# One ordered list of steps per engine and turn, with PSUM banks assigned anew

### What does this kernel compute?

```python
x = L0_attn_x                                   # (32, 256, 128) f32
h = layernorm(x)
q, k, v = silu(dwconv(h @ Wq)), silu(dwconv(h @ Wk)), silu(dwconv(h @ Wv))
q, k = normalise(rope(q)), normalise(rope(k))
beta, alpha = sigmoid(h @ bw + bb), exp(-exp(A_log) * softplus(h @ gkw + gkb + dt_bias))
for t in range(256):                            # per head, the state S is 64 x 64
    o[t] = q[t] @ S + D * dot(q[t], k[t]) * v[t]
    S = alpha[t] * (S - beta[t] * outer(k[t], k[t] @ S)) + beta[t] * outer(k[t], v[t])
x = x + (h @ Wg * silu(rmsnorm(o) * onorm)) @ Wo
y = layernorm(x)
h2 = layernorm(y) * ln1_g + ln1_b
y2 = y + softmax_attention(h2) @ fWo
m = layernorm(y2) * ln2_g + ln2_b
e = experts(m)                                  # gelu(m @ W1[e] + b1) @ W2[e] + b2, the best 2 of 8
x = x + y2 + top2(softmax(m @ Wg2)) . e
```

### What does the change do?

The spine and its milestones go. ORDER holds one list for each engine; an entry `alpha:5@1` is step 5 of `alpha` for the batch that began one turn ago. Every step of all streams is in the list, the heads, the rounds of the elimination and the two sequence halves included. A turn runs through the list; the number of turns stays 35. BANK gives each use of a PSUM bank a bank of its own choice out of all eight, whatever its stream. Two pieces of work change engine: the whole elimination is done by DVE, and the scaling of the four layer norms goes from DVE to ScalarE (ACT), with a small DVE instruction for the shift.

```diff
-LAG = {"front": -1, "V": 0, "back": 0, "attn": 1, "experts": 2}
-BACK_BANKS, CONV_BANK, MISC_BANK = 3, 3, 4
-SIDE = (
-    ("start", steps("front", ("stat", 0))),
-    (("head", 1), steps("attn", ("norm", 0)) + steps("experts", ("up", 0))),
...
-    (("block", 2), steps("V", ("turned", 0), ("v", 2), ("copy", 0)) + steps("attn", ("fqk", 0)) + steps("V",
-      ("turned", 1), ("v", 3), ("copy", 1), ("turned", 2)) + steps("attn", ("fv", 0)) + steps("V", ("copy", 2))),
...
+ORDER = {
...
+    "act": """
+        gelu:2@3 xln:0@0 gelu:3@3 osilu:0@2 osilu:1@2 vtap:0@1 yT:0@2 yT:1@2 yT:2@2 gelu:4@3 yT:3@2 vsilu:0@1 xT:0@0
+        diag:0@1 vtap:1@1 diag:1@1 diag:2@1 ln1:0@2 gate:0@0 gelu:5@3 vtap:2@1 ln2:0@2 diag:3@1 vcopy:0@1 gelu:6@3
...
+    "pe": """
+        down:0@3 alpha:5@1 kk:1@1 wT:0@3 kk:2@1 alpha:6@1 alpha:7@1 up:2@3 up:3@3 b2:0@3 alpha:8@1 kk:3@1 alpha:9@1
+        alpha:10@1 down:1@3 v:0@1 yT:0@2 yT:1@2 alpha:11@1 alpha:12@1 kk:4@1 yT:2@2 up:4@3 Wo:0@2 yT:3@2 alpha:13@1
...
+    "dve": """
+        norms:0@1 kk:0@1 alpha:3@1 stat:0@0 kk:1@1 alpha:4@1 GT:0@1 kk:2@1 kk:3@1 alpha:5@1 wT:0@3 shift:0@0 alpha:6@1
+        kk:4@1 alpha:7@1 alpha:8@1 moe:0@3 kk:5@1 kk:6@1 expert:0@3 alpha:9@1 y:0@2 alpha:10@1 y:1@2 kk:7@1 alpha:11@1
...
+        fac:3@1 fshift:1@2 v:2@1 blocks:0@1 expert:2@3 solve:0@1 solve:1@1 solve:2@1 solve:3@1 kT:0@1 fqk:0@2
+        solve:4@1 alphaT:0@0 solve:5@1 solve:6@1 fv:0@2 expert:3@3 solve:7@1 solve:8@1 solve:9@1 v:3@1 solve:10@1
...
+BANK = """
+    GT:0=6 KS:0=3 KS:1=1 QS:0=7 QS:1=5 S:0=1 Wo:0=0 alpha:0=2 alpha:1=0 alpha:2=3 alpha:3=7 alpha:4=1 alpha:5=2
...
-        def turns(eng, back, side):
+        def turns(eng, order, steps):
             def one(i):
...
+                for name, n, lag in order:
+                    index = batch(i, lag)
+                    if index is not None:
+                        steps[name](index, n)
...
-                for r in range(SPLIT, SB - 1):
-
-                    n, w, signalled = SB - 1 - r, r + 1 - SPLIT, 2 + 2 * (r - SPLIT)
-                    pool.wait_ge(p_blk.sem, p_blk.at(i, signalled))
-                    tmp_ = tmpp.rearrange("p a b -> p (a b)")[:, 0:n * w].rearrange("p (a b) -> p a b", a=n)
-                    g.tensor_tensor(tmp_, Eb[:, r + 1:, r:r + 1].to_broadcast([P, n, w]),
-                                    X[:, r:r + 1, SPLIT:r + 1].to_broadcast([P, n, w]), ALU.mult).then_inc(p_blk.sem, 1)
...
-                    n, w = SB - 1 - r, min(r + 1, SPLIT)
+            def eliminate(i, r):
+                n, w = SB - 1 - r, r + 1
+                dve.wait_ge(v_blk.sem, v_blk.at(i, 1 + 2 * r))
...
+                v.tensor_tensor(tmp_, Eb[:, r + 1:, r:r + 1].to_broadcast([P, n, w]),
+                                X[:, r:r + 1, 0:w].to_broadcast([P, n, w]), ALU.mult).then_inc(v_blk.sem, 1)
+                dve.wait_ge(v_blk.sem, v_blk.at(i, 2 + 2 * r))
+                v.tensor_tensor(X[:, r + 1:, 0:w], X[:, r + 1:, 0:w], tmp_, ALU.subtract).then_inc(v_blk.sem, 1)
...
-            def ln_apply(i, x_, mv_, rs, out_, sig, rsig, rk):
+            def ln_shift(i, mv_, rs, shift_, sig, rsig, rk):
                 dve.wait_ge(rsig.sem, rsig.at(i, rk))
-                for t in range(NT):
-                    v.tensor_scalar(out_[:, t, :], x_[:, t, :], mv_[:, t, 0:1], rs[:, t:t + 1], ALU.subtract,
-                                    ALU.mult).then_inc(sig.sem, 1)
+                v.scalar_tensor_tensor(shift_[:], mv_[:, :, 0], -1.0, rs[:], ALU.mult, ALU.mult).then_inc(sig.sem, 1)
...
+            def apply(out_, x_, rs, shift_, done):
+
+                for t in range(NT):
+                    ins = s.activation(out_[:, t, :], x_[:, t, :], ACT.Identity, bias=shift_[:, t:t + 1],
+                                       scale=rs[:, t:t + 1])
+                ins.then_inc(done.sem, 1)
```

More of the change, by code:

```diff
@@ L48 @@
 SB = 32
-SPLIT = 8
 GW = P + 1
@@ L104, in uses_of @@
[L104 to L137, removed]
@@ L140, in steps @@
[L140 to L148, removed]
@@ L149 @@
[L149 to L156, removed]
@@ new lines, with __init__, at, steps_of @@
+class Signal:
+    def __init__(self, sem, per):
+        self.sem, self.per = sem, per
+    def at(self, i, k):
+        if isinstance(i, tuple):
+            return i[0] * self.per + (k - i[1] * self.per)
+        return i * self.per + k
+def steps_of(text):
+    found = []
+    for word in text.split():
+        step, _, lag = word.partition("@")
+        name, _, n = step.partition(":")
+        found.append((name, int(n), int(lag)))
+    return found
+STEPS = {engine: steps_of(text) for engine, text in ORDER.items()}
@@ new lines @@
+BANK_OF = {}
+for word in BANK.split():
+    use, _, number = word.partition("=")
+    BANK_OF[use.partition(":")[0], int(use.partition(":")[2])] = int(number)
+TURNS = 1 + max(lag for found in STEPS.values() for _, _, lag in found)
+EMPTIED = {}
+for n in range(H):
+    EMPTIED["alpha", n] = "v_Gam", n + 1
+    EMPTIED["kk", n] = "v_NP", n + 1
+    EMPTIED["max", n] = "v_mx", n + 1
+    EMPTIED["st", n] = "a_pT", n + 1
+    EMPTIED["h1", n] = "a_h1", n + 1
+for n in range(NC):
+    EMPTIED["qk", n] = "v_conv", 6 * (n + 1)
+    EMPTIED["rep", n] = "a_QK6", 2 * n + 2
+    EMPTIED["y", n] = "v_moe", n + 2
@@ new lines @@
+for n in range(4):
+    EMPTIED["v", n] = "v_convV", 6 * (n + 1)
+    EMPTIED["vT", n] = "a_V", n + 1
+    EMPTIED["top", n] = "a_W", 4 * (n // 2) + n % 2 + 1
+    EMPTIED["cross", n] = "v_R", 4 * (n // 2) + n % 2 + 1
+    EMPTIED["low", n] = "a_W", 4 * (n // 2) + n % 2 + 3
+    EMPTIED["o", n] = "v_O", n + 1
+    EMPTIED["g", n] = "a_g", n + 1
+    EMPTIED["yT", n] = "a_yT", n + 1
+    EMPTIED["mrow", n] = "v_mrow", n + 1
+for n in range(2):
+    EMPTIED["kT", n] = "v_Kt", 5 + n
+    EMPTIED["join1", n] = "a_T1", n + 1
+    EMPTIED["join2", n] = "a_Z", n + 1
+    EMPTIED["KS", n] = "v_R", 3 + n
+    EMPTIED["QS", n] = "v_QS", n + 1
+    EMPTIED["pv", n] = "a_ctx9", n + 1
+    EMPTIED["ctx", n] = "v_ctx", 2 * n + 2
@@ new lines @@
+OPENS = {("kk", c): [("kk", 2 * c), ("kk", 2 * c + 1)] for c in range(NC)}
+OPENS.update({("sums", c): [("sums", 0)] * (c == 0) for c in range(NC)})
+OPENS.update({("Wo", t): [("Wo", 0)] * (t == 0) for t in range(NT)})
+OPENS.update({("pv", n): [("pv", n // 2)] * (n % 2 == 0) for n in range(4)})
+OPENS.update({("up", n): [("h1", n)] for n in range(2 * NE)})
+OPENS.update({("down", n): [("y", n)] for n in range(NE)})
+OPENS["sumsT", 0] = []
+FILLS = {("sumsT", 0): [("sums", 0)]}
+FILLS.update({("sums", c): [] for c in range(NC)})
@@ L215, in program, with opens, fills @@
+FILLS.update({("Wo", t): [("Wo", 0)] * (t == NT - 1) for t in range(NT)})
+FILLS.update({("pv", n): [] for n in range(4)})
+def opens(step):
+    return OPENS.get(step, [step])
+def fills(step):
+    return FILLS.get(step, opens(step))
+IN_TURN = [(use, lag) for name, n, lag in STEPS["pe"] for use in opens((name, n))]
+FILLED = [(use, lag) for name, n, lag in STEPS["pe"] for use in fills((name, n))]
 def program(nc, a, out):
     B = a["x"].shape[0]
+    FIRST, LAST = TURNS, B - 1
     signals = {}
@@ L266, in carry_waits, with bank @@
             eng.sem_inc(passed, 1)
[L268 to L290 removed]
+        def bank(name, n=0):
+            return banks[BANK_OF[name, n]]
@@ L684, in _, with number, load_gates_input @@
-            for i in range(-1, min(3, B + 2)):
-                one(i)
-            if B > 5:
-                with sp.Fori(3, B - 2) as i:
-                    one((i, 0))
-            for i in range(max(3, B - 2), B + 2):
-                one(i)
+            def number(i, ahead):
+                return i[0] + (ahead - i[1]) if isinstance(i, tuple) else i + ahead
+            def load_gates_input(i, n):
+                hold(xnT_ready.sem, xnT_ready.at(i, 1))
+                if prev(i) is not None:
+                    hold(*full_at(prev(i), "g", 3))
+                sp.dma_start(xnG[:], xnT[:]).then_inc(xnG_in.sem, 16)
@@ new lines, in load_second_half, with load_expert @@
+            def load_second_half(i, n):
+                hold(v_QK.sem, v_QK.at(i, NC))
+                if prev(i) is not None:
+                    hold(*full_at(prev(i), "QS", 1))
+                sp.dma_start(QK1[:], QK[:, 1]).then_inc(QK1_in.sem, 16)
+            def load_expert(m, e):
+                if e + 2 >= NE and m == B - 1:
+                    return
+                hold(*full_at(m, "h1", 2 * e + 1))
+                hold(*full_at(m, "y", e))
+                expert((e + 2) % NE)
@@ L828, in _ @@
+            turns(pool, STEPS["pool"], {
+                "rstd": root_x, "nrm": lengths, "X": unit, "Dv": direct, "R1": right_side, "QSadd": with_state,
+                "root": root, "norm": normalise, "frstd": root_ln, "xs": two_x, "vscale": scale_values, "dots": dots,
+                "cos": by_cos, "sin": by_sin})
         @block.scalar
@@ new lines, in first_tap_v @@
+            def first_tap_v(i, m):
+                act.wait_ge(*full_at(i, "v", m))
```

(197 more changed lines are left out.)

1657 lines of the change are left out of this document (685 added, 972 removed).

### What does the profiler show before the change?

The page is one execution under the profiler, slowest core; times in us unless marked ns, Lnnn a source line. Parts: engine busy times, 40 slices in busy tenths (PEclk is TensorE's granted clock), DMA queues, the critical chain, the costliest instruction groups (busy, mean ns, idle before and its releaser), DMA issues.

```text
span 7067.6 us, 126933 instructions
## 1 busy us (share of the span) xinstructions
PE 5137.7 (73%) x40448; PEld 3663.3 (52%) x40448; DVE 4870.4 (69%) x11585; ACT 3485.1 (49%) x5995; POOL 2615.7 (37%) x2957
## 2 busy tenths in 40 slices
PE   3677777777767777777777677777777777777776
PEld 2455555555545555555555455555455454555555
DVE  5667777667776677776677776677766777767752
ACT  2345554545554545545555545455444555455533
POOL 3444333344333444333443334343333433334420
PEclk6677877777877878777778778777777787777777
DMA  1000010000010100110000101000100001000001
GB/s 47 8 20 25 24 34 30 28 26 27 27 34 27 31 22 24 34 34 24 28 25 27 34 27 31 25 28 26 34 27 28 25 24 34 30 28 28 25 25 44
DMA packets 214675, 199.48 MB, mean 28 GB/s; under 512 B 13848, under 2 KB 176416, under 8 KB 209696
## 3 DMA queue, kind: packets, MB, share of 16 engines
q1 hardware_dynamic: 213920, 190.01, 8.9%
HBM read 148.02 MB, written 4.19 MB: 22 GB/s over the span
## 4 chain that ended last, share of the span: by engine, by line
PE 41%; issue 23%; DVE 19%; ACT 10%; POOL 6%; DVEq 1%; ACTq 0%; DMA 0%; SPq 0%; POOLq 0%
PE bank L1039 38%; DVE acc L1433 3%; PE bank L1043 3%; DVE NP L1575 3%; DVE tmpb L1602 2%; DVE mx L1684 2%; DVE Gam L1566 2%; ACT acc L854 2%; POOL fo L716 1%; ACT h L1026 1%; ACT L883 1%; POOL QK L816 1%; POOL nrm L728 1%; DVE Gam L1605 1%; ACT acc L877 1%
## 5 line engine op out<-in xcount | busy, mean ns | idle before, releaser
L1039 PE MATMUL bank<-QK 64*128 64x256 f32 (+1 forms) x4096 | 858.2, 427 | 628.9 <-DVE NP L1575 298.3
L1433 DVE SCALAR_TENSOR_TENSOR acc<-bank,conv_w,acc 128x255 f32<-128x255 f32 (+2 forms) x2304 | 931.8, 473 | 379.7 <-ACT acc L854 197.5
L1039 PEld LDWEIGHTS bank<-QK 64*128 64x128 f32 (+1 forms) x4096 | 358.1, 173 | 1059.4 <-issue 378.1
L1026 ACT ACTIVATE h<-bank,b 128x256 f32<-128x256 f32 x1024 | 415.8, 473 | 611.2 <-PE bank L1039 607.5
L854 ACT ACTIVATE acc<-bank,conv_b,conv_w 128x256 f32<-128x256 f32 x512 | 260.8, 559 | 868.6 <-PE bank L1039 716.3
L1039 PE MATMUL bank<-mT,W 128*128 128x256 f32 x2048 | 665.5, 483 | 24.4 <-DMA W<-in_W 22.6
L789 POOL TENSOR_TENSOR frstd<-fmv,neg_half 128x2 f32<-128x2 f32 x96 | 66.8, 696 | 1350.7 <-DVE fmv L1416 1350.7
L1039 PEld LDWEIGHTS bank<-mT,W 128*128 128x128 f32 x2048 | 502.2, 255 | 121.1 <-DMA W<-in_W 24.1
L1039 PE MATMUL bank<-W,h 128*128 128x128 f32 x4096 | 515.7, 280 | 55.4 <-DVE QK L1701 51.4
L810 POOL TENSOR_TENSOR sq<-acc 128x256 f32<-128x256 f32 x256 | 186.4, 728 | 973.7 <-ACT acc L860 973.7
L1039 PEld LDWEIGHTS bank<-W,h 128*128 128x128 f32 x4096 | 490.9, 194 | 105.6 <-DVE QK L1701 63.0
(11 more groups left out here) (227 smaller groups left out, 11769.9 us busy)
## 6 DMA issues: line engine op xcount, KB each, us to landing
W<-in_W SPq DMA_DIRECT2D x512, 256.0 KB, 2.9
QK<-QK SPq DMA_DIRECT2D x32, 1024.0 KB, 5.4
xin<-in_x SPq DMA_DIRECT2D x32, 128.0 KB, 2.2
x<-in_x SPq DMA_DIRECT2D x32, 128.0 KB, 2.2
xnG<-xnT SPq DMA_DIRECT2D x32, 128.0 KB, 2.0
out<-moe SPq DMA_DIRECT2D x32, 128.0 KB, 2.0
NP<-in_c_alpha_sel SPq DMA_DIRECT2D x1, 1024.0 KB, 5.0
Wqkv<-in_Wq SPq DMA_DIRECT2D x1, 512.0 KB, 6.1
```

The lines of the kernel that those rows point to most:

```text
L1026: ins = s.activation(h1[:, n % 2, f, :], ps[:, q, :], ACT.Gelu_apprx_tanh, bias=b1[:, n, f:f + 1])
L1039: return mm(out_, lhsT, rhs, start=first, stop=last)
L1433: v.scalar_tensor_tensor(acc[:, n % 2, m, j:T], ps[:, m, 0:T - j], conv_w[:, kind, c, PAD - j:KT - j], acc[:, n % 2, m, j:T], ALU.mult, AL ...
```

### What were the times without the change?

| what | value |
|---|---|
| median of three runs | 7063.38 us |
| the profiled execution's span | 7067.6 us |
| mean granted TensorE clock | 0.776 of full |
| ACT busy | 3485.1 us, 49% |
| POOL busy | 2615.7 us, 37% |
| chain that ended last: PE, issue, DVE, ACT, POOL | 41%, 23%, 19%, 10%, 6% |

### What was predicted before the run?

The prediction took no engine to bound the kernel, only waits from a coarse program order. 7063 us less 640 us of PE's idle time gave 6420 us, range 6000 to 6900; DVE's moved work did not enter the sum.

### Did it help?

The kernel now needs 9.1% less time.

The changed kernel takes 6427.57 us, the median of four runs (6396.31 to 6454.0), against 7065.78 us of the kernel before on the same chip: ratio 0.9092, with a 95% interval of 0.9063 to 0.9122. It is 638 us faster. The profiled execution is the slowest of the four, with a span of 6452.2 us. These are the page's lines of the changed kernel: span, busy time and share of each engine, and the chain that ended last by engine.

What follows compares the result with a forecast made beforehand.

Steps and rivals of the forecast that it cites:

- a third of PE's idle time: Whole kernel: of the 1929.9 us in which PE idles, about 640 us would go; the rest stays as waits, filling and draining.
- the term for DVE: DVE's busy time: 4870.4 us, less scalings moved to ACT, plus added elimination columns, would end near 4730 us.
- No engine is the limit; the order is: Whole kernel: PE is busy 5137.7 of 7067.6 us, DVE 4870.4; both idle at unfed steps though other batches' steps could run.
- DVE's three longest waits: DVE's waits summing to 845.5 us, each spread over dozens of occasions of a few us, were called signature of coarse interleaving.
- Scans and key products run ahead: Decay scans, key products and elimination rounds would run several steps ahead, free of fixed banks, acting on waits; no separate size.
- Too coarse an interleaving: Program order across all engines: DVE's waits, 845.5 us in three, were said to come from coarse order, not a missing resource.
- The elimination's added columns: Elimination on DVE: some 4600 more elements a turn at about 0.93 ns each, 4.3 us a turn, 137 us in all.
- The layer norms: Two layer-norm scalings, 4.41 and 4.34 us of DVE a turn, go to ACT: about 280 us over 32 batches.
- The other side: Fixed lists and shared banks stall unrelated work, 5 us net in each of 35 turns: about 7240 us; chance of slower 0.18.

### Why was the prediction right, and where it was not?

The prediction was 6420 us and the measured median is 6427.57. The direction and the main cause held. That the number came within 8 us is luck: its main term, a third of PE's idle time, was an estimate that no chain of waits stood behind, and the term for DVE was mis-sized.

**No engine is the limit; the order is.** This held for the order and the banks taken together. With the new lists and banks alone, layer norms and elimination put back on the engines of before, the kernel takes 6495.11 us against 7070.38 (ratio 0.9181): the order and the banks together are the main cause, worth 575 of the 638 us. The two moves of work alone, in the old order, gave 7080.6 us (ratio 1.0016), although DVE was busy for 108 us less. On top of the new order they bring the ratio from 0.9181 to 0.9092, some 63 us. Work taken off an engine paid here only with the new order.

**A third of PE's idle time, about 640 us, would go.** PE's idle time went from 1929.9 to 1341.9 us, 588 us or 30%, and its busy time fell by 27. The traces show what stands behind it. A turn is one batch's loop through the shared tile Gam (decay scans and key products of 16 heads, elimination, sequence, the turn's end), and over some 25 turns of each trace it fell from 215.0 to 196.6 us on average: 10.3 us in its end, 11.5 in the heads, 3.3 in the elimination, less 6.6 by which the sequence grew. By an estimate, most of that growth is TensorE's clock: in the turns compared, PE was busy for 12% longer in the sequence with 3% more matmuls, while the granted clock there fell from 0.85 to 0.74. In one turn of the old trace with 0.78 there, the sequence took 50.1 us instead of 47.6. The prediction had no term for it.

**DVE's three longest waits, of a few us each, are the sign of a coarse order.** Two of the three fit. The longest, for the convolution's tile from ACT, 325.2 us, was 32 stops of 10.2 us on average, so one long stop in each turn. With the new order it fell to 64.0 us in 63 stops.

**Scans and key products run ahead, freed from fixed banks.** Shown in part. Holding PE to two decay rows and one pair of key products ahead of DVE in the changed kernel gave 6582.87 us, 150 us of the gain lost, and the heads alone grew, by 4.0 us in the turn compared. Putting the first three decay scans of a batch behind the end of the turn again gave 6482.16 us, 49 us lost.

**Too coarse an interleaving, not a missing resource.** Two coarse moves in the old order fit this, without proving it. Hanging router and choice on the next turn's heads cut the turn's end from 24.2 to 12.0 us, lengthened the heads by 12.4 and left the time at 7071.31 us, unchanged. Moving four experts' steps from the heads to the elimination made it 7541.94 us: with one milestone for all engines, a consumer comes up right behind its producer on every engine, and DVE's wait for the experts rose from 247.8 to 672.5 us. In the new lists it is 41.3 us, while PE's wait for DVE's step at the experts rose from 1.1 to 104.6 us: each engine meets a step at its own place, and DVE now mostly comes to an expert after PE has done it. That the common milestone is the cause is read off the program; no run changed it alone. The Trainium skill says, in "PSUM — Partial Sum Buffer", Engine vs sequencer instructions, that the queues of ScalarE, VectorE and GpSimd are strictly first in, first out and that matmuls start and complete in program order. The trace agrees: those 672.5 us are 199 stops at the one line that adds up the experts, while rounds of another batch's elimination stood behind it in DVE's program.

**DVE would end near 4730 us.** This term missed: 4490.3. The elimination's added columns were priced at 137 us on top of the old total, and the two lines of the elimination went from 721.0 to 703.7 us instead. The price per element was about right (rounds of 192 and 256 elements take some 357 and 425 ns in the new trace, 1.06 ns an element against the 0.93 assumed); the total it was added to was not undisturbed. It held rounds that had run beside a busy POOL: in the old order the subtraction of the round with 120 elements took 1772 ns on average, the two instructions of the rounds with 112 elements 265 and 280 ns. In one turn the slow round lasted from 2932.66 to 2935.72 us, and POOL ran two multiplications from 2931.79 to 2935.59. With order and banks alone changed, the narrow rounds took 642.8 us; the added columns then cost 61 us more, and in the old order 60 (721.0 to 781.3). The layer norms went about as foreseen, by two omissions that nearly cancel: the sum took two of the four scalings, 280 us, but all four left DVE, 305.4 us, and 47.2 came back as shifts, a net 258. With order and banks alone changed, the same 11585 DVE instructions took 4612.7 us instead of 4870.4. The forecast of the time did not use this term, so the miss did not move it.

**The other side**, late evictions of shared banks stalling unrelated work at 5 us a turn, did show, but more was removed than they added. In the changed kernel PE waits for DVE to empty a bank that another stream is to use:

```profile
PE bank L1033 <- DVE Gam L1569: 131.4, 61, 3.6
...
PE bank L1033 <- DVE moe L1795: 104.6, 61, 3.0
```

Of the first wait, for decay scans, 67.8 us stand before the router and 54.7 before the experts; of the second, for the experts' sums, 77.9 us stand before products of the attention and 26.7 before a convolution. None of these takes the data of what it waits for. The four are 227 us, 7.1 a turn; before, PE waited 1.1 us for the experts' sums and 187.4 us for decay scans, all of it within their own stream. What this rival had wrong is the balance: PE's wait for the key products' reader alone fell from 298.3 to 15.3 us, and its idle time as a whole is 588 us less. How much of the 227 us lies on the path is not shown.

Open is the split between lists and banks: neither the new lists with the old banks nor the old order with the new banks was run. Nor is the rest of the gain put down to single steps: 638 us less 150 for the head start, 49 for the early scans and 63 for the moves leave some 376, if the three add up, which no run shows. A better coarse placement of the experts than the one tried may exist.

### What carries over to other kernels?

Where no engine is full, find the loop that makes a turn (here a tile that the next batch overwrites), cut it into pieces that add up, and compare pieces: here a move that shortened one by 12.2 us and lengthened the next by 12.4 was worth nothing, and neither were 108 and 169 us of DVE's busy time saved in the old order. Give each engine its own list, so that a consumer's step can stand well behind its producer's; a common milestone for all engines can make each handover a wait. Banks shared by all streams buy a head start and bring waits between streams, so count both. Before adding a term to an engine's busy time, look whether that total holds instructions that ran beside another engine and were slowed by it.

### What did the runs show of the hardware?

Some of DVE's instructions took several times longer beside POOL than without it. In one turn of the kernel before, the two scaling instructions of `hn` on DVE took 4.41 us, from 3028.97 us to 3033.38, while POOL ran two multiplications; POOL's timeline there (start us, duration us) is

```profile
3028.99 1.90 POOL L721 TENSOR_TENSOR Gam<-Gam,fo 128x1024 f32<-128x1024 f32 x1
3030.96 2.34 POOL L723 TENSOR_TENSOR Gam<-Gam,onorm 128x1024 f32<-128x1024 f32 x1
```

and DVE's pair ends with POOL's second one, at 3033.3 us. The same scaling from another tile, with POOL idle in the turn looked at, averaged 338 ns an instruction, against 2163 here; with only the order and banks changed this group's mean fell to 952 ns. The Trainium skill, in "SBUF — State Buffer", Who interferes with whom, states that DVE in a two-port mode and POOL share a port pair that one of them holds for a whole instruction. The trace agrees: the two DVE instructions last 4.41 us, about as long as the two of POOL, 1.90 and 2.34 us.
